# Source one-hots once per tile, target one-hots mostly on ScalarE, stores on one queue, in the matrix fill of a graph network kernel

**Trace summary.** One profiled execution on the slowest core, in us unless ns is written; L12 is line 12 of the kernel. 1 busy time (PEld: TensorE's weight loads), 2 busy tenths in 40 slices (PEclk: granted clock), 3 DMA queues, 4 the chain that ended last, 5 costly groups with the idle time before them and its releaser, 6 DMA issues. The chain is left out here.

```text
span 9163.4 us, 175178 instructions
## 1 busy us (share of the span) xinstructions
PE 7233.7 (79%) x30975; PEld 5480.4 (60%) x30976; DVE 6143.6 (67%) x11256; ACT 1230.9 (13%) x5089; POOL 5051.3 (55%) x5672
## 2 busy tenths in 40 slices
PE   0899969899999777774567788766888876787886
PEld 0899969788888444441245566553666554465664
DVE  1333346588885677770057889956888975788896
ACT  0222211100001000000011111120111111111111
POOL 0777730177663588880047667507776623776660
PEclk9999999899998999996679899878999896898997
DMA  9444446455552233337657767626777653676672
GB/s 43 105 119 121 120 111 187 131 154 154 154 151 82 71 110 110 110 110 292 236 130 199 195 194 205 176 59 175 205 199 201 195 141 89 187 207 193 195 204 69
DMA packets 1397343, 1394.40 MB, mean 152 GB/s; under 512 B 735957, under 2 KB 986574, under 8 KB 1396932
## 3 DMA queue, kind: packets, MB, share of 16 engines
q1 hardware_dynamic: 928212, 753.13, 28.8%
q0 software_dynamic: 163424, 409.43, 18.3%
q10 hardware_dynamic: 305424, 228.61, 7.9%
HBM read 1068.57 MB, written 322.01 MB: 152 GB/s over the span
## 5 line engine op out<-in xcount | busy, mean ns | idle before, releaser
L665 POOL DMA_INDIRECT gx<-table_g,gi x2352 | 2533.0, 1077 | 1145.8 <-issue 638.8
L1599 PE MATMUL ps<-work,ohT 128*128 128x273 f32 x5280 | 1417.4, 414 | 288.2 <-DVE work L1371 138.5
L1599 PEld LDWEIGHTS ps<-work,ohT 128*128 128x128 f32 x5280 | 1040.2, 200 | 796.1 <-issue 508.4
L1581 PE MATMUL ps<-rows,oh 128*128 x5280 | 1366.5, 405 | 156.9 <-issue 84.0
L1581 PEld LDWEIGHTS ps<-rows,oh 128*128 128x128 f32 x5280 | 1055.5, 203 | 454.4 <-issue 283.9
L2127 POOL TENSOR_SCALAR oh<-gx,lin 128x196 f32<-128x196 f32 x1176 | 888.5, 774 | 81.7 <-POOL lin L2123 81.5
L665 POOL DMA_INDIRECT gx<-table_r,gi x784 | 744.1, 949 | 307.9 <-issue 193.8
L1584 PE MATMUL ps<-gx,ident 128*128 x1320 | 720.2, 628 | 234.0 <-POOLq L642 232.9
L1852 PE MATMUL ps<-work,oh 128*128 128x272 f32 x3520 | 862.2, 398 | 42.6 <-issue 28.5
L665 POOL DMA_INDIRECT gx<-table_t,gi x784 | 742.8, 947 | 267.7 <-issue 216.2
L2138 PE MATMUL ps<-oh 128*128 128x196 f32 x2352 | 671.1, 367 | 220.6 <-DVE oh L2105 217.2
(11 more groups left out here) (336 smaller groups left out, 9250.1 us busy)
## 6 DMA issues: line engine op xcount, KB each, us to landing
oh<-hotT_d SPq DMA_DIRECT2D x660, 256.0 KB
ohT<-hot_d SPq DMA_DIRECT2D x660, 256.0 KB
dense_d<-big SPq DMA_DIRECT2D x588, 98.0 KB
dense_d<-big ACTq DMA_DIRECT2D x588, 98.0 KB
hotT_d<-ohT SPq DMA_DIRECT2D x220, 256.0 KB
hot_d<-oh ACTq DMA_DIRECT2D x220, 256.0 KB, 2.0
oh<-hot_d SPq DMA_DIRECT2D x220, 256.0 KB
ohT<-hotT_d SPq DMA_DIRECT2D x220, 256.0 KB
```

The lines of the kernel that those rows point to most:

```text
L665: pool.indirect_dma_start(m.gx[:, u, k, 0:w], None, table, bass.IndirectOffsetOnAxis(m.gi[:, odd, u * K + k:u * K + k + 1].bitcast(U32), 0 ...
L1581: ins = nc.tensor.matmul(to[:, k * cols:(k + 1) * cols], m.oh[:, u, k, :], rows, start=not near or k == far, stop=not near)
L1599: ins = nc.tensor.matmul(sums(half), m.ohT[:, half, k * P:(k + 1) * P], rhs(half)[:, k, :], start=(k == 0), stop=(k == K - 1))
```

**Timings so far.**

- median of 3 runs: 9160.57 us (9159.5 to 9172.37)
- profiled execution, its own time: 9165.04 us
- its span in the trace: 9163.4 us
- TensorE matmul busy: 7233.7 us (79%)
- VectorE busy: 6143.6 us (67%)
- GpSimd busy: 5051.3 us (55%)
- ScalarE busy: 1230.9 us (13%)
- the fill: 3060 to 4135 us of the span
- in the fill: matmul, VectorE, GpSimd busy: 856.67, 837.29, 943.29 us
- in the fill: granted TensorE clock, share of the DMA engines: 1.00, 0.33

**Computes.**

```python
def _L2_gnn_ref(emb, edge_weight, row, col, num_layers):   # row = dst, col = src
    w = edge_weight[:, None]
    X = emb
    for _ in range(num_layers):                            # 3
        msgs = w * X[col]
        X = jax.ops.segment_sum(msgs, row, num_segments=n)
    return X
```

**Change tried.**

- `dense_plan` turns the high parts and weights of the tiles with transposes, so they exist once per tile (`t_hi`, `t_w`) and no longer once per visit. It also makes two lists of whole numbers: the tile of each visit (`v_tile`) and, for each tile, the count of visits after which it is done (`t_done`).
- GpSimd makes the source one-hot once per tile, multiplied by the weight, in a ring of eight. Before it overwrites a slot it waits until the tile that was there is done.
- TensorE loads the number of the tile of each visit into a register, to pick the slot. The idle product is gone.
- Target one-hots carry no weight. VectorE makes those of slot 0 and ScalarE those of slots 1 to 3, each by Square and then Relu.
- All stores are issued by SyncE.

```diff
@@ dense_plan
             for k in range(3):
                 ins = pick(key_t, k, bank(3 + k))
             ins.then_inc(s("picked"), 1)
-            for k in range(2):
-                ins = pick(hi_t, k, bank(6 + k))
+            for c in range(TC):
+                ins = nc.tensor.transpose(turned((6, 7), c), hi_t[:, c, :], m.ident[0:TP, 0:TP])
             ins.then_inc(s("picked"), 1)
-            pick(hi_t, 2, bank(0))
             pe.wait_ge(s("edge_weight"), 16)
-            pick(w_t, 0, bank(1))
-            ins = pick(w_t, 1, bank(2))
-            pe.wait_ge(s("v_keys"), 1)
-            pick(w_t, 2, bank(3)).then_inc(s("picked"), 1)
+            for c in range(TC):
+                ins = nc.tensor.transpose(turned((0, 1), c), w_t[:, c, :], m.ident[0:TP, 0:TP])
+            ins.then_inc(s("picked"), 1)
...
@@ dense_fill, VectorE
-                need(dve, s("made"), v - RING + 1)
-                nc.vector.tensor_scalar(spots[:, u, :], m.iota_row[:, :], m.v_key[:, bass.ds(v, 1)],
-                                        m.v_w[:, bass.ds(v, 1)], ALU.is_equal, ALU.mult).then_inc(s("hot"), 1)
+                if u in by_dve:                                   # (0,)
+                    need(dve, s("made"), v - RING + 1)
+                    nc.vector.tensor_scalar(spots[:, u, :], m.iota_row[:, :], m.v_key[:, bass.ds(v, 1)], None,
+                                            ALU.is_equal).then_inc(s("hot_dve"), 1)
@@ dense_fill, ScalarE
+                need(act, s("made"), v - RING + 1)
+                nc.scalar.activation(apart[:, u, :], m.iota_row[:, :], ACT.Square, bias=m.v_key[:, bass.ds(v, 1)],
+                                     scale=-1.0).then_inc(s("apart"), 1)
+                act.wait_ge(s("apart"), n + 1)
+                nc.scalar.activation(spots[:, u, :], apart[:, u, :], ACT.Relu, bias=m.ones[:, 0:1], scale=-1.0
+                                     ).then_inc(s("hot_act"), 1)
@@ dense_fill, GpSimd
+            def turn(i, odd):
+                t = i * RING
+                need(pool, s("high"), t)
+                nc.gpsimd.tensor_copy(numbers[:, 0, :], m.t_hi[:, bass.ds(t, RING)]).then_inc(s("numbers"), 1)
+                nc.gpsimd.tensor_copy(numbers[:, 1, :], m.t_w[:, bass.ds(t, RING)]).then_inc(s("numbers"), 1)
+                later = not isinstance(i, int) or i > 1
+                if later:
+                    _, done = nc.values_load_multi_w_load_instructions(
+                        m.t_done[0:1, bass.ds(t - AHEAD, RING)], engines=(mybir.EngineType.Pool,), min_val=1, max_val=VISITS)
+                pool.wait_ge(s("numbers"), 2 * (i + 1))
+                for u in range(RING):
+                    if later:
+                        pool.wait_ge(s("made"), done[u])
+                    pool.sem_inc(s("place"), 1)
+                    nc.gpsimd.tensor_scalar(his[:, odd * RING + u, :], m.hi_no[:, :], numbers[:, 0, u:u + 1],
+                                            numbers[:, 1, u:u + 1], ALU.is_equal, ALU.mult).then_inc(s("high"), 1)
@@ dense_fill, TensorE
-                pe.wait_ge(s("hot"), v + 1)
-                pe.wait_ge(s("high"), v + 1)
+                tile = pe.value_load(m.v_tile[0:1, bass.ds(v, 1)], min_val=0, max_val=tiles - 1)
...
+                pe.wait_ge(s("high"), tile + 1)
                 need(pe, s("summed"), v - RING + 1)
-                nc.tensor.matmul(m.ps[:, u, 0:HIS], spots[:, u, :], his[:, u, :], start=True, stop=True
-                                 ).then_inc(s("made"), 1)
-                nc.tensor.matmul(m.ps[:, RING + u, :], m.ident_b[:, :], filler, start=True, stop=True)
+                nc.tensor.matmul(m.ps[:, u, 0:HIS], spots[:, u, :],
+                                 his[:, bass.ds(tile & (AHEAD - 1), 1), :].rearrange("p a h -> p (a h)"),
+                                 start=True, stop=True).then_inc(s("made"), 1)
@@ dense_fill, stores
-            store(sp, (0, 2))
-        @block.scalar
-        def _(act):
-            store(act, (1, 3))
+            def body(i, u):
+                v = i * RING + u
+                home = sp.value_load(m.v_home[0:1, bass.ds(v, 1)], min_val=0, max_val=NWIN + RING - 1)
+                sp.wait_ge(s("summed"), v + 1)
+                sp.dma_start(m.dense_d.rearrange("(w p) h -> w p h", p=P)[bass.ds(home, 1)].rearrange("a p h -> (a p) h"),
+                             sums[:, u, :]).then_inc(s(f"stored{u}"), 16)
+            groups(sp, body, turns)
```

More of the change, by code:

```diff
@@ L165, in allocate @@
     at = DENSE_AT + 4 * VISITS
-    m.v_key, m.v_hi, m.v_w, m.win_no = (m.big[:, at + n * VISITS:at + (n + 1) * VISITS] for n in range(4))
+    m.v_key, m.win_no = (m.big[:, at + n * VISITS:at + (n + 1) * VISITS] for n in (0, 3))
+    m.t_hi, m.t_w = (m.big[:, at + n * VISITS:at + n * VISITS + TC * TP] for n in (1, 2))
     m.gx_all = sb("gx", [P, RING * K * TAB3])
@@ L171, in allocate @@
     m.v_home = m.gx_all[0:1, VISITS:2 * VISITS].bitcast(I32)
+    m.v_tile = m.gx_all[0:1, 0:VISITS].bitcast(I32)
+    at = 3 * VISITS + HIS
+    m.t_done = m.gx_all[0:1, at:at + TC * TP].bitcast(I32)
     m.gi = sb("gi", [P, 2, RING * K], I32)
@@ L1953, in dense_plan @@
     tile_col = m.rows[0:TP, 5 * VISITS + 8:5 * VISITS + 8 + TC]
+    at = 5 * VISITS + 16
+    last_i = m.rows[0:TP, at:at + TC].bitcast(I32)
+    done_col = m.rows[0:TP, at + TC:at + 2 * TC]
     spill, home = m.XT[0:1, 0:VISITS], m.gx[0:1, 0, :, :].rearrange("p k w -> p (k w)")[:, 0:VISITS]
@@ L1960, in bank, with turned @@
         return m.ps[:, n, 0:VISITS // 3]
+    def turned(banks, c):
+        return m.ps[:, banks[c // 4], c % 4 * TP:(c % 4 + 1) * TP]
     with ExitStack() as ctx:
@@ L1998, in _ @@
             ins.then_inc(s("full"), 1)
+            step(nc.vector.tensor_scalar(last_i, dst_i[:, :, P - 1], WIN.bit_length() - 1, None, ALU.arith_shift_right))
+            step(nc.vector.tensor_copy(done_col, last_i))
+            step(nc.vector.tensor_scalar(done_col, done_col, float(NWIN - 1), 1.0, ALU.min, ALU.add))
+            nc.vector.tensor_tensor(done_col, done_col, tile_col, ALU.add).then_inc(s("dones"), 1)
             dve.wait_ge(s("src"), 16)
@@ L2024, in _ @@
             step(nc.vector.tensor_tensor(home[:, 0:VISITS - 1], spill[:, 0:VISITS - 1], win_no[0:1, 0:VISITS - 1], ALU.add))
-            nc.vector.tensor_copy(m.v_home[:, :], home)
+            step(nc.vector.tensor_copy(m.v_home[:, :], home))
+            nc.vector.tensor_scalar(m.v_tile[:, :], tile_of[0:1, :], float(TC * TP - 1), None, ALU.min)
             dve.wait_ge(s("picked"), 1)
@@ L2029, in _ @@
                                                in1=bank(3 + k), op0=ALU.mult, op1=ALU.add).then_inc(s("v_keys"), 1)
+            dve.wait_ge(s("picked"), 4)
+            for c in range(TC):
+                nc.vector.tensor_copy(m.t_done[:, c * TP:(c + 1) * TP], turned((2, 3), c)[0:1, :])
         @block.scalar
         def _(act):
-            act.wait_ge(s("picked"), 2)
-            for k in range(2):
[L2035 to L2039, removed]
+            for n, (t, banks) in enumerate(((m.t_hi, (6, 7)), (m.t_w, (0, 1)))):
+                act.wait_ge(s("picked"), 2 + n)
+                for h in range(2):
+                    lo, hi = (0, 4) if not h else (4, TC)
+                    nc.scalar.copy(t[:, lo * TP:hi * TP], m.ps[:, banks[h], 0:(hi - lo) * TP]).then_inc(s("copied"), 1)
         @block.tensor
@@ L2063, in _ @@
             ins.then_inc(s("picked"), 1)
-            for k in range(2):
-                ins = pick(hi_t, k, bank(6 + k))
+            for c in range(TC):
+                ins = nc.tensor.transpose(turned((6, 7), c), hi_t[:, c, :], m.ident[0:TP, 0:TP])
             ins.then_inc(s("picked"), 1)
-            pick(hi_t, 2, bank(0))
             pe.wait_ge(s("edge_weight"), 16)
-            pick(w_t, 0, bank(1))
-            ins = pick(w_t, 1, bank(2))
-            pe.wait_ge(s("v_keys"), 1)
-            pick(w_t, 2, bank(3)).then_inc(s("picked"), 1)
-def dense_fill(nc, m):
-    spots = m.one_hots[:, 0:RING * P].rearrange("p (n q) -> p n q", n=RING)
-    at = RING * P
-    his = m.one_hots[:, at:at + RING * HIS].rearrange("p (n h) -> p n h", n=RING)
+            for c in range(TC):
+                ins = nc.tensor.transpose(turned((0, 1), c), w_t[:, c, :], m.ident[0:TP, 0:TP])
+            ins.then_inc(s("picked"), 1)
+            pe.wait_ge(s("dones"), 1)
+            pe.wait_ge(s("v_keys"), 3)
+            for c in range(TC):
+                ins = nc.tensor.matmul(turned((2, 3), c)[0:1, :], done_col[:, c:c + 1], m.ident[0:TP, 0:TP], start=True, stop=True)
+            ins.then_inc(s("picked"), 1)
+def dense_fill(nc, m):
+    AHEAD = 2 * RING
+    tiles = TC * TP
+    spots = m.ohT[:, 0, :].rearrange("p (n q) -> p n q", n=RING)
+    apart = m.ohT[:, 1, :].rearrange("p (n q) -> p n q", n=RING)
+    his = m.one_hots[:, 0:AHEAD * HIS].rearrange("p (n h) -> p n h", n=AHEAD)
     sums = m.big[:, 0:RING * HIS].rearrange("p (n h) -> p n h", n=RING)
```

(35 more changed lines are left out.)

**After the run.** Change in run time: +6.0%.

| | before | after |
|---|---|---|
| median | 9160.03 us | 9713.61 us (9689.29 to 9716.28) |
| ratio | | 1.0598, 95% interval 1.0576 to 1.0619 |
| profiled span | 9163.4 us | 9712.6 us |
| first to last store of the fill | 3063.1 to 4137.5 us: 1074 us | 3039.8 to 4685.0 us: 1645 us |
| per visit | 0.914 us | 1.400 us |

The change made the kernel 6% slower. The fill takes 571 us more, the plan 24.5 us less, and 571 - 24.5 = 546 us is all but 3 us of the difference between the two spans. All other stages together moved by no more than those 3 us.

What follows compares the result with a forecast made beforehand. SyncE's single store queue was to bound the fill at 1.28 us a store: 9160 + 430 for the fill - 25 for the plan = 9565 us, taken as 9550 us for possibly shorter loads; range 9440 to 9680 us.

Steps and rivals of the forecast that it cites:

- Where the change acts, and that the single store queue would bound it: The fill, 1075 us of 1176 visits: GpSimd's pace of 0.914 us each gives way to SyncE's, now issuing every store.
- 1.22 to 1.33 us a store, 1.28 likeliest: SyncE's queue in the fill: estimated time per store, making 1505 us, 430 us more than before.
- loads that get shorter without a second queue beside them: SyncE's loads in the fill: possibly a little shorter with one queue, taking the forecast from 9565 to 9550 us.
- No other engine should reach that: The fill: no engine besides SyncE was expected to need the estimated 1.28 us per visit.
- 0.7 to 0.9 us per visit in all: GpSimd in the fill, left alone: 784 one-hots at 0.774 us, about 607 us, plus copies and four register loads per turn.
- about 25 us less: The plan: two thirds of the picking products, 47.5 us in two groups, give way to small transposes.
- The strongest way to no slowdown: SyncE alone needs about 0.93 us a store: fill about 1090 us, kernel 9150 us; chance of within 0.2% 0.03.

**Why the prediction missed: right queue, too short a store, and a second chain unseen.**

The forecast was 9550 us (9440 to 9680); the kernel took 9713.61 us. The sign was right. The forecast slowdown, 390 us, is 0.7 of the 554 us measured.

**The main cause.** The fill of 1176 visits went from 0.914 us a visit, set by GpSimd, to 1.400 us, set by register and issue steps that the change puts on two sequencers once per visit. SyncE loads each store's place and issues it: with nothing but all stores moved to SyncE, the kernel before took 9718.26 us, one store every 1.379 us. TensorE loads each visit's tile: with the load of the place taken off SyncE, so that its queue waited 884.8 us, the changed kernel still took 9678.99 us, 1.388 us a visit. With TensorE's load, its address steps and two of three turns of its loop taken away instead it took 9676.73 us, 1.380 us a visit. With both away it took 9234.63 us, 1.009 us a visit. Either chain makes nearly the whole loss alone, so undoing one brings under 40 us and undoing both 479 us.

**Where the change acts, and that the single store queue would bound it.** The forecast was that all stores on SyncE would make that queue the limit of the fill. Right. Each of two queues took 1.43 us of its own per store before, hidden behind 1.83 us per pair of visits; one queue for every visit is no longer hidden.

**"1.22 to 1.33 us a store, 1.28 likeliest: 1176 x 1.28 = 1505 us, 430 us more than before."** This is the term that was mis-sized. A queue that sets the pace needs 1.379 us a store, a fill of 1621 us, which is 546 us more. The forecast took the 1.43 us per store of the kernel before (period less waits) and marked it down by 0.15 us, naming only that the loop turns once in four stores and not once in two. The measured discount is 0.05 us. The period less the waits was nearly the answer, and the size of the discount was a guess that no row carried. The forecast also allowed for loads that get shorter without a second queue beside them, and they did: the load of the place took 350 ns on average in the kernel before and 290 ns with all stores on SyncE. With 546 us in place of 430 the forecast's sum gives 9681 us, still 33 us short.

**"No other engine should reach that."** Wrong. TensorE's sequencer got a load, the work on its number, a check and address steps per visit, on top of the loop's turn that it had before: in the changed kernel one visit's weight loads start 1.26 to 1.38 us after the last one's in the body and 1.69 us over the turn. It adds little time, since the store queue alone would have made 1.379 us of the 1.400 us, but it decides what a repair is worth. The kernel before has the same kind of load on TensorE in other stages, at about 300 ns with 150 ns of work on the number behind it, so at least this part could have been priced:

```profile
L1573 PEldq FUSED_REGOPS  x939: 46/151/162, 4667.8 to 8943.6; - x188
L1573 PEldq TENSOR_LOAD <-blk_i x660: 295/303/400, 4667.4 to 8943.3; - x165
```

**GpSimd "0.7 to 0.9 us per visit in all".** Also short, for it kept 774 ns as the price of a one-hot that the change also multiplies by the weight. The weighted one-hot takes 1019 ns where the unweighted took 774 ns, and with the four register loads of a turn the engine runs at 1.009 us a visit once the two chains are gone. It did not show in the time, hidden under 1.400 us. It would have kept even a repaired kernel slower than before: with both chains gone it took 9234.63 us, and only with the loads gone from GpSimd too did it reach 8990.17 us, a ratio of 0.982, in a form that reads no tile and place numbers any more and so does not compute the layer.

**The plan, "about 25 us less".** Right: 24.5 us.

**The strongest way to no slowdown, a store of 0.93 us made of the listed durations alone.** Its terms, 282 + 1.5 x 152 + 336 + 120 ns, make 0.97 us and not 0.93, a kernel of about 9196 us, so even this way led to a small slowdown. It fell: the gaps between the steps belong to the queue, with or without a second queue beside it (1.379 us with ScalarE issuing no stores). The Trainium skill, Perfetto Trace Analysis, section "Sequencer-only Instruction (DRAIN, etc)", says that the profiler reports only the execution of a sequencer's instruction, and that fetching, waiting and passing on its semaphore lie outside. The trace agrees: with all stores on SyncE its listed steps in the fill sum to 0.98 us a store, and the period is 1.379 us.

**The clock.** The forecast gave the missing idle product no cost. The granted clock fell from 1.00 to 0.50 of full speed in the fill, and this is not why the kernel is slower: with the idle product put back the clock was 0.82 and the kernel took 9691.88 us, a ratio of 1.0593 against 1.0598. TensorE's weight loads stood as far apart there, within 0.01 us by the median at each place of the loop's body, as at a clock of 0.50 in the run without the load of the place. With only the stores moved, and the idle product in place, the clock was 0.79 and the kernel as slow.

The Trainium skill, DMA: Bandwidth & Descriptors, section "Issuing engines are not separate DMA queues", says that issuing from several engines saves only the sequencer's time to start a DMA, usually small beside the DMA itself. The first half agrees with these runs: the DMA engines are busy for 0.22 of the fill after and 0.33 before, so they are the limit in neither, and what the second queue had saved was sequencer time. The second half does not carry over to a store of 98 KB whose address is loaded per visit: 0.22 of 1.400 us is about 0.31 us of the DMA engines' time a store, an estimate, against 1.379 us on the issuing side.

What stays open is a part of 0.01 to 0.02 us a visit: the changed kernel runs at 1.400 us while its two chains alone run at 1.379 and 1.388 us. The trace says where the difference to the run with only the stores moved lies: by the median the stores at three of the four places in the loop's body are as far apart in both (1.29, 1.34 and 1.65 us), and at the remaining one it is 1.31 us against 1.25 us. How the two chains hold each other up there is not shown.

**What to carry to other kernels.**

A register load per item is a cost per item on that engine's sequencer, and it appears as busy time of no engine. The load, the work on its number and the check are listed at about 0.5 us, but they cost more: SyncE's stores stood 1.25 to 1.34 us apart within the loop's body with them, and 0.62 us at the closest places without them. When a change halves the queues or adds a load per turn, add up the sequencer's steps by the distance between two starts, not by their durations, and do it for every engine that gets one. When undoing one suspect brings next to nothing, undo two together before dropping either: 35 and 37 us became 479 us here. And an engine relieved of a third of its operations is only relieved if each stays as cheap, which here it did not (774 to 1019 ns, and four loads per turn).

**What was not expected of the hardware.**

- A product of TensorE whose operand's address comes from a loaded number follows the one before by 1.25 us or more (all but 1% of them in the changed kernel), although the load itself is listed at 304 ns, and although the product is busy for only 1.02 us even at the low clock. By the median the distances at a granted clock of 0.50 (no load of the place on SyncE) and of 0.82 (idle product back) agree within 0.01 us.
- GpSimd's comparison of 128x196 numbers took 774 ns, and 1019 ns when a multiplication by a second per-partition number was added. VectorE's one-hot of 128x128 took 414 ns on average with its multiplication and 289 ns without, but that is not the price of the multiplication: the shortest took 171 and 164 ns, and with the multiplication kept and only the stores moved the average was 373 ns. What stretches them is not shown.
- TensorE was granted 0.50 of its clock through the fill with its matmul row busy for 1192.93 of 1645 us, and 0.88 in the run without any register load, with no idle product in either.
